# Convolution with its leaky step last and half of its column sums on ScalarE; routing with its step rows one batch behind

### What is the reference?

```python
x = x + conv(_ln_c(x), bias, up_filter, down_filter)   # x: (8, 512, 64, 64)
#   conv: y = upfirdn(x, up 2) + bias; y = where(y >= 0, y, 0.2 * y) * sqrt(2)
#         y = clip(y, -256, 256); y = upfirdn(y, down 2)
t = to_tokens(x)                                       # (8, 4096, 512)
t = t + moe(_ln_t(t), gate_w, gate_b, w1, w3, w2)      # 64 experts, 8 per token, 1024 slots each
#   moe: w, idx = gate(x2); pos = running count of each expert's tokens
#        xb[idx, pos] = x2 (dropped beyond slot 1023)
#        h = silu(xb @ w1) * (xb @ w3); y = sum over the 8 of w * (h @ w2)
x = from_tokens(t, x)
```

### Which lines change?

In the convolution the high half of `w` and `x` and the high half of `z` change places on ScalarE; `z_relu` and `z_leaky` stand last in each iteration and take lag 6 in place of 7; VectorE's clip comes first and its norm sums (bn_stats) late. VectorE makes sums of the even columns only; for each odd column ScalarE does a Copy and a Square, each with `accum_out`. GpSimd's `z` steps take lag 7 in place of 8. TensorE's order stays.

In the routing ScalarE makes the step rows of batch b-1 in iteration b, three tiles before and one after the square root; the normalised tokens `xn` are made on GpSimd. The step rows of the last batch follow in a block of their own.

```diff
 convolution, ScalarE
+            def part(n, k, u):
...
+                for f, func in enumerate((ACT.Copy, ACT.Square)):
+                    m = act.activation(odd_x[:, f], column(n, k, 1), func,
+                                       accum_out=odd[:, f, bass.ds(k // SPAN, 1), bass.ds(k % SPAN, 1)]
+                                       .rearrange("p a w -> p (a w)"))
+                m.then_inc(s_odd, 1)
             def lead(k, u, stats_too):
-                g, on = gated(k, 7)                                          # z_relu, first
-                        act.activation(zr[:, a:b], z_ps[:, a:b, 0:3 * UP], ACT.Relu, scale=0.2).then_inc(s_zr, 1)
                 g, on = gated(k, 5)
                     act.activation(VD[0][:, o].rearrange("p i a -> p a i"), v_ps[:, :, 0:2 * VW],
                                    ACT.Copy).then_inc(s_vh, 1)
+                g, on = gated(k, 7)                                          # moved up
+                    act.wait_ge(s_clip, g + 1)
+                    act.activation(ZD[0][:, o].rearrange("p a b -> p (a b)"), zk[:, o], ACT.Copy).then_inc(s_zh, 1)
+                g, on = gated(k, 9)                                          # before: after x_hi
+                    act.activation(WR[0][:, o], wr_ps[:, 0:(CG + 1) * H], ACT.Copy).then_inc(s_wh, 1)
                 if s == 0:
                         act.activation(XD[0][:, 1 - u // 2], xn[:, 1 - u // 2], ACT.Copy).then_inc(s_xh, 1)
-                ...                                                          # w high half, then z high half
+                g, on = gated(k, 0)
+                if on and stats_too:
+                    part(state["n"] + 1, g % G, u)
                 g, on = gated(k, 8)
                     act.activation(ZT16[:, s], Z16[:, s, :, 0:CG, MAIN:UP], ACT.Copy).then_inc(s_zt, 1)
+                g, on = gated(k, 6)                                          # z_relu, last
+                        act.activation(zr[:, a:b], z_ps[:, a:b, 0:3 * UP], ACT.Relu, scale=0.2).then_inc(s_zr, 1)
 convolution, VectorE, order of an iteration
-  part (two bn_stats), z_leaky (lag 7), v_lo (5), w_lo (9), clip (7), out (10)
+  clip (7), v_lo (5), out (10), w_lo (9), part (one bn_stats), z_leaky (6)
 routing, ScalarE
+            def past_tile(b, s, i):
+                if i == 0:
+                    act.wait_ge(s_dd, step(b, "edge"))
+                wait(act, s_oh, (b - 1) * TB + i + 1)
+                for k in range(TOPK):
+                    m = edge_row(act, s, i, k)
+                m.then_inc(s_ba, 1)
             def iteration(b, blk, q, s):
+                for i in range(TB - 1):
+                        past_tile(b - 1, 1 - s, i)
                 deviation(b + 1)
+                    past_tile(b - 1, 1 - s, TB - 1)
+                copied(b + 2, s)
+                x_hi(b, s)
                 scored(b + 1)
-                act.wait_ge(s_dd, step(b, "edge"))
-                for i in range(TB):
-                        m = act.activation(past_lo[:, i, k, 0:EDGES], edges16[:, 0:EDGES], ACT.Sign, bias=...)
-                normed(b + 1, 1 - s)
-                copied(b + 2, s)
 routing, GpSimd
+            def normed(b, s):
+                for i in range(TB):
+                    m = pool.tensor_scalar(xn[:, i], xt[:, s, i], mv[:, i, 0:1], rstd[:, i:i + 1], ALU.subtract, ALU.mult)
             def iteration(b, blk, q, s):
-                x_lo(b + 1, 1 - s)
+                x_lo(b, s)
+                normed(b + 1, 1 - s)
 routing, VectorE
+                past(0, 6)
                 dve.wait_ge(s_sg, b + 1)
```

More of the change, by code:

```diff
@@ L85, in conv_phase @@
         ring = sb("x_ring", [P, RING, W])
-        parts = sb("parts", [P, NCH, W, 6])
-        means2 = sb("means2", [P, NCH, W, 2])
+        parts = sb("parts", [P, NCH, W // 2, 6])
+        means2 = sb("means2", [P, NCH, W // 2, 2])
+        odd = sb("odd_sums", [P, 2, NCH, W // 2])
+        odd_x = sb("odd_x", [P, 2, SPAN * JG])
         sums = sb("sums", [P, 2, W])
@@ L116, in conv_phase @@
         s_zero, s_ld = sem("zeroed"), [sem("x_loaded_even"), sem("x_loaded_odd")]
-        s_part, s_sum = sem("parts_ready"), sem("sums_ready")
+        s_part, s_odd, s_sum = sem("parts_ready"), sem("odd_columns_summed"), sem("sums_ready")
         s_mom, s_momr, s_var, s_std, s_stat = (sem("moments_mm"), sem("moments_read"), sem("var_ready"),
@@ L163, in slot, with column @@
             return bass.ds((k % (2 * G)) * JG, n * JG)
+        def column(n, k, w):
+            return ring[:, bass.ds((n % 2) * PAIRS + (k // SPAN) * (SPAN * JG), SPAN * JG),
+                        bass.ds(k % SPAN * 2 + w, 1)].rearrange("p j w -> p (j w)")
         def x_loaded(eng, q):
@@ L241, in lead @@
             def lead(k, u, stats_too):
-                g, on = gated(k, 8)
-                s = u % 2
+                g, on = gated(k, 7)
+                s, o = u % 2, 1 - u % 2
                 if on:
@@ L246, in lead @@
                     wait(pool, s_wmm, g - 1)
-                    pool.tensor_tensor(ZD[1][:, s].rearrange("p a b -> p (a b)"), zk[:, s],
-                                       ZD[0][:, s].rearrange("p a b -> p (a b)"), ALU.subtract).then_inc(s_zl, 1)
+                    pool.tensor_tensor(ZD[1][:, o].rearrange("p a b -> p (a b)"), zk[:, o],
+                                       ZD[0][:, o].rearrange("p a b -> p (a b)"), ALU.subtract).then_inc(s_zl, 1)
                     pool.wait_ge(s_zl, g + 1)
-                    pool.tensor_tensor(ZC16[:, s], Z16[:, s, :, CG:CG + 1, MAIN:UP].broadcast_to([P, 2, CG, REM]),
+                    pool.tensor_tensor(ZC16[:, o], Z16[:, o, :, CG:CG + 1, MAIN:UP].broadcast_to([P, 2, CG, REM]),
                                        corner_mask.rearrange("p (a c r) -> p a c r", a=1, r=REM)
@@ L287, in _ @@
                 act.dma_start(b_col[r:r + CG, :], bias_cols).then_inc(s_bias, 16)
+            def part(n, k, u):
+                if u == 0:
+                    x_loaded(act, n * G + k // SPAN * SPAN + (SPAN - 1))
+                wait(act, s_odd, n * G + k)
+                for f, func in enumerate((ACT.Copy, ACT.Square)):
[3 more added lines that the diff above has]
+                m.then_inc(s_odd, 1)
             def boundary(n):
+                state["n"] = n
                 act.wait_ge(s_var, n + 1)
@@ L294, in lead @@
                 s, o = u % 2, 1 - u % 2
-                g, on = gated(k, 7)
[L296 to L299, removed]
-                        act.activation(zr[:, a:b], z_ps[:, a:b, 0:3 * UP], ACT.Relu, scale=0.2).then_inc(s_zr, 1)
                 g, on = gated(k, 5)
@@ L306, in lead @@
                                    ACT.Copy).then_inc(s_vh, 1)
+                g, on = gated(k, 7)
+                if on:
+                    act.wait_ge(s_clip, g + 1)
+                    wait(act, s_wmm, g - 1)
+                    wait(act, s_zc, g - 1)
+                    act.activation(ZD[0][:, o].rearrange("p a b -> p (a b)"), zk[:, o], ACT.Copy).then_inc(s_zh, 1)
+                g, on = gated(k, 9)
+                if on:
+                    act.wait_ge(s_wmm, g + 1)
+                    wait(act, s_omm, g - 1)
+                    act.activation(WR[0][:, o], wr_ps[:, 0:(CG + 1) * H], ACT.Copy).then_inc(s_wh, 1)
                 if s == 0:
@@ L328, in lead @@
                     act.activation(ZT16[:, s], Z16[:, s, :, 0:CG, MAIN:UP], ACT.Copy).then_inc(s_zt, 1)
+                g, on = gated(k, 6)
+                if on:
+                    for n, (a, b) in enumerate(PARTS_Z):
+                        act.wait_ge(s_zmm, 2 * g + n + 1)
+                        wait(act, s_zk, 2 * (g - 1) + n + 1)
+                        act.activation(zr[:, a:b], z_ps[:, a:b, 0:3 * UP], ACT.Relu, scale=0.2).then_inc(s_zr, 1)
+            state = {"n": -1}
+            for u in range(4):
+                part(0, u, u)
+            with act.Fori(1, G // 4) as i:
+                for u in range(4):
+                    part(0, i * 4 + u, u)
             over_groups(act, lead, boundary)
@@ L360, in part @@
                     x_loaded(dve, n * G + k // SPAN * SPAN + (SPAN - 1))
[L361 to L365, removed]
+                dve.bn_stats(parts[:, bass.ds(k // SPAN, 1), bass.ds(k % SPAN, 1), :].rearrange("p a w f -> p (a w f)"),
+                             column(n, k, 0)).then_inc(s_part, 1)
@@ L367, in boundary @@
             def boundary(n):
-                dve.wait_ge(s_part, (n + 1) * (NCH * W))
+                dve.wait_ge(s_part, (n + 1) * G)
                 dve.sem_inc(s_pass, 1)
+                dve.wait_ge(s_odd, (n + 1) * G)
+                dve.sem_inc(s_pass, 1)
+                by_parity = sums[:].rearrange("p a (w o) -> p a o w", o=2)
                 fields = parts[:].rearrange("p a w (o f) -> p a w o f", f=3)
                 mean, spread = fields[:, :, :, :, 1:2], fields[:, :, :, :, 2:3]
```

(113 more changed lines are left out.)

4 lines of the change are left out of this document (removed).

### What does the profiler show before the change?

The page is one execution under the profiler, slowest core; times in us unless marked ns, Lnnn a source line. Parts: engine busy times, 40 slices in busy tenths (PEclk is TensorE's granted clock), DMA queues, the critical chain, the costliest instruction groups (busy, mean ns, idle before and its releaser), DMA issues. The chain is left out here.

```text
span 6919.2 us, 180965 instructions
## 1 busy us (share of the span) xinstructions
PE 5461.1 (79%) x64000; PEld 3846.6 (56%) x64001; DVE 4341.0 (63%) x8947; ACT 3715.6 (54%) x6112; POOL 4134.2 (60%) x3009
## 2 busy tenths in 40 slices
PE   3787777787777778777654555499999999999984
PEld 2666666666666666666544444355555555555544
DVE  6777777777777777766556666455555444555531
ACT  2666666666666666666566666444444444444431
POOL 3777777777777777777311011156666666666641
PEclk9999999999999999999866666699999999999996
DMA  6322333223332332212322222378888888888868
GB/s 133 87 84 81 87 87 87 79 85 87 87 88 77 88 87 81 65 60 66 106 94 84 95 89 83 96 165 174 174 174 174 174 174 174 174 174 174 174 131 313
DMA packets 851877, 824.28 MB, mean 119 GB/s; under 512 B 570418, under 2 KB 637106, under 8 KB 851764
## 3 DMA queue, kind: packets, MB, share of 16 engines
q1 hardware_dynamic: 727840, 507.73, 24.7%
q0 software_dynamic: 122304, 314.64, 22.3%
q10 hardware_dynamic: 1620, 0.64, 0.0%
HBM read 382.47 MB, written 440.40 MB: 119 GB/s over the span
## 5 line engine op out<-in xcount | busy, mean ns | idle before, releaser
L247 POOL TENSOR_TENSOR z<-z_leaky,z 128x1242 f16<-128x1242 f32 x512 | 1263.8, 2468 | 663.5 <-ACT z L323 628.7
L323 ACT ACTIVATE z<-z_leaky 128x1242 f16<-128x1242 f32 x512 | 634.3, 1239 | 1142.5 <-DVE z_leaky L425 1142.5
L409 DVE SCALAR_TENSOR_TENSOR z_leaky<-z_ps,z_relu 128x828 f32<-128x828 f32 (+1 forms) x1024 | 775.8, 799 | 736.0 <-ACT z_relu L300 736.0
L1320 POOL DMA_INDIRECT tokens<-e_y,e_scatter_ids x512 | 797.7, 1558 | 627.6 <-ACT e_y L1366 510.5
L442 PE MATMUL z_ps<-c_up_cols_hi,v_hi 128*128 128x138 f16 (+1 forms) x5120 | 947.6, 230 | 0.0
L442 PE MATMUL z_ps<-c_up_cols_lo,v_hi 128*128 128x138 f16 (+1 forms) x5120 | 934.7, 224 | 0.0
L442 PE MATMUL z_ps<-c_up_cols_hi,v_lo 128*128 128x138 f16 (+1 forms) x5120 | 934.3, 224 | 0.0
L442 PE MATMUL w_ps<-c_down_main_hi,z 128*128 128x64 f16 x8192 | 446.9, 194 | 584.3 <-issue 430.8
L442 PEld LDWEIGHTS w_ps<-c_down_main_hi,z 128*128 128x128 f16 x8192 | 396.9, 98 | 726.1 <-issue 725.9
L1433 PE MATMUL e_h_ps<-e_xt_hi,e_w_hi 128*128 128x512 f16 x2048 | 776.9, 379 | 1.0 <-DVE e_xt_lo L1386 1.0
L1433 PE MATMUL e_h_ps<-e_xt_lo,e_w_hi 128*128 128x512 f16 x2048 | 777.0, 379 | 0.0
(11 more groups left out here) (229 smaller groups left out, 16130.3 us busy)
## 6 DMA issues: line engine op xcount, KB each, us to landing
e_w_f<-w_dram SPq DMA_DIRECT2D x192, 512.0 KB, 5.6
normed_rows<-zeros SPq DMA_DIRECT2D x132, 576.0 KB, 4.8
tokens<-zeros SPq DMA_DIRECT2D x132, 512.0 KB, 4.8
x_ring<-x_dram SPq DMA_DIRECT2D x128, 512.0 KB, 4.1
out_dram<-out_sb SPq DMA_DIRECT2D x512, 128.0 KB, 2.0
normed_rows<-r_rows SPq DMA_DIRECT2D x28, 1152.0 KB, 4.4
r_xs<-out_dram SPq DMA_DIRECT2D x31, 1024.0 KB, 5.2
tokens<-r_xt SPq DMA_DIRECT2D x28, 1024.0 KB, 6.5
```

Source lines behind the costliest of these rows:

```text
L247: pool.tensor_tensor(ZD[1][:, s].rearrange("p a b -> p (a b)"), zk[:, s], ZD[0][:, s].rearrange("p a b -> p (a b)"), ALU.subtract).then_in ...
L323: act.activation(ZD[0][:, o].rearrange("p a b -> p (a b)"), zk[:, o], ACT.Copy).then_inc(s_zh, 1)
L409: dve.scalar_tensor_tensor(out=zk[:, o, a * 3 * UP:b * 3 * UP].rearrange("p (a b) -> p a b", b=3 * UP), in0=z_ps[:, a:b, 0:3 * UP], scalar ...
L1320: pool.indirect_dma_start(xtok, bass.IndirectOffsetOnAxis(ap=scatter_ids[:, s, t:t + 1], axis=0), yb[:, s, t], None, compute_op=ALU.add).t ...
```

### How long did it take before?

| what | value |
|---|---|
| timed, median of 3 runs | 6913.89 us (6902.67 to 6919.34) |
| profiled execution, its own time | 6920.81 us |
| its span in the profile | 6919.2 us |
| PE, DVE, ACT, POOL busy, whole span | 79%, 63%, 54%, 60% |
| convolution, 1500 to 2000 us: PE, DVE, ACT, POOL busy | 396.68, 390.07, 321.76, 393.36 us of 500 |
| routing, 3500 to 4200 us: PE, DVE, ACT, POOL busy | 358.06, 425.64, 443.46, 77.39 us of 700 |
| TensorE's granted clock in these two stretches | 0.99, 0.64 |

### What did the forecast say?

The prediction took a ScalarE-VectorE ring to pace the convolution (6.33 us an iteration) and one serial ring the routing (36.5 us a batch). 6914 + 90 (convolution) - 250 (routing) gave about 6755 us, range 6620 to 6900 us.

### Faster or slower?

The kernel needs nearly the same time, 0.25% less.

The changed kernel takes 6895.35 us (median of 15 runs, 6887.66 to 6902.27), the kernel before 6913.04 us beside it: a ratio of 0.9975, 95% interval 0.9967 to 0.9983. It is about 18 us faster, where 159 us were forecast.

A forecast was written before the change was run, and what follows sets the result against it.

The forecast's parts named there:

- The sign: Whole kernel: forecast faster by over 0.3% with chance 0.84, within 0.3% 0.06, slower 0.10.
- The convolution is a ring of ScalarE and VectorE, and comes out about 90 us slower because the reads and w_hi enter it as v_lo and w_lo leave.: Convolution: ring of 6.33 us an iteration comes to 6.4 to 6.8 us; about 90 us slower.
- The last image, without reads: Convolution, last 64 groups: they have no sums and save about 25 us.
- the ring's low end: Convolution: lower bound of the ring's forecast length after the change, 6.4 us of 6.4 to 6.8 us.
- VectorE's saved bn_stats was hidden.: Convolution: the bn_stats taken off VectorE had been hidden in its wait; no size given.
- The routing's ring falls from 36.5 to about 27.5 us a batch and saves about 250 us.: Routing: one serial ring of 36.5 us a batch falls to about 27.5 us; 28 batches save about 250 us.
- The five terms: Routing ring: selection 14 us, last step tile 3.2, its listing 2, counts, positions and logits 5.5, scores and waits 2.5.
- Counts, positions and logits, 5.5 us.: Routing ring: counts on TensorE, then VectorE's positions and logits, stay in the ring at 5.5 us a batch.
- Selection, 14 us.: Routing ring: VectorE's selection to the variance stays in the ring at 14 us a batch.
- The last tile's listing, 2 us.: Routing ring: listing of the last step tile on TensorE stays in the ring at 2 us a batch.
- It ends slower if each read holds ScalarE for 0.9 us and GpSimd's xn slows the routing.: Convolution and routing: 540 us lost to reads, routing gives back only 150 us, about 7280 us; slower given 0.10.

### Why was the prediction wrong?

**The main cause of the outcome** is that work was put at the wrong moment in both halves: the convolution's half lost more by it than it could give, the routing's half more than it kept. In the convolution ScalarE and VectorE form a ring, a closed chain of instructions each of which waits for an earlier one, and its length is the time of an iteration. The two accumulating reads (the Copy and the Square) stand on ScalarE inside this ring, between the high half of `z` and `z_relu`. Moved alone to where ScalarE waits for VectorE's clip, ahead of the high half of `z`, they let the kernel take 6637.85 us in place of 6895.35 us (interval of its ratio to the kernel before 0.9581 to 0.9613). With the reads of the iterations left out altogether, so that later images take the first one's odd-column sums, it took 6632.36 us. With the reads moved, the convolution ends at 3185 us, where it ended at 3381 us before and at 3443 us after. So this place costs 257 us, and turns the convolution's gain into a loss of 62 us. In the routing, GpSimd's work slows VectorE beside it. With GpSimd's low half of the normalised tokens (`x_lo`) cut to 8 of 512 columns the kernel took 6820.83 us, 74.5 us less; with the normalised tokens (`xn`) made on ScalarE again as well it took 6786.87 us, 34 us less again. What is left, 79 us gained and 62 us lost, is the small difference measured. The sign came out as forecast only by this narrow margin.

Point by point:

- *The convolution is a ring of ScalarE and VectorE, and comes out about 90 us slower because the reads and w_hi enter it as v_lo and w_lo leave.* Right in mechanism and nearly in size: 62 us slower. The reads were put at 0.4 to 0.9 us and measured 0.81 us. Two terms were off and partly cancelled. The last image, without reads, ran at 5.50 us an iteration in place of 6.29 us and saved about 64 x 0.79 = 50 us, where 25 us were forecast. The reads for the first image, made ahead of the iterations, were put at nothing and cost 15 us: the first `z_leaky` started at 130.3 us in place of 115.5 us, and at 115.3 us with all sums back on VectorE. By the forecast's own terms the ring's low end is 6.3 us rather than 6.4 us, which changes nothing here.
- *VectorE's saved bn_stats was hidden.* Right before the change. Behind the change it is not: with the sums of both columns put back on VectorE, behind w_lo and ahead of z_leaky, the kernel took 6818.54 us and the iteration 6.45 us, as z_leaky then waited for VectorE itself.
- *The routing's ring falls from 36.5 to about 27.5 us a batch and saves about 250 us.* **This is the step that failed.** The ring's links were named rightly, but a batch took 33.7 us and the stage saved 79 us. Of the 171 us that are missing, runs put 74.5 us and 34 us down to GpSimd beside VectorE, and the traces about 41 us to the ends of the blocks. (The five terms add up to 27.2 us, not 27.5; that slip is small beside the miss.) The terms that were too small:
  - *Counts, positions and logits, 5.5 us.* The durations came from the kernel before, where GpSimd's `x_lo` ran while VectorE was idle or busy with other instructions. Now `x_lo` is released just ahead of `r_over`, VectorE's comparison of the positions with their limit, and `r_over` takes 3.05 us in the mean in place of 0.42 us. With `x_lo` cut to 8 of 512 columns it took 0.42 us again and the kernel 6820.83 us: 74.5 us, the largest single term.
  - *Selection, 14 us.* From its first instruction (`r_sg`) to the variance (`r_ve`) it took 15.5 us. `xn` on GpSimd lengthens VectorE's 32 rows of is_hi, from 337 to 374 ns each; taken away from GpSimd as well, it gave 34 us more.
  - *Nothing was put down for the end of a block of four batches.* Within a block the batches follow each other every 32.2 to 32.5 us, round a block's end as a rule after 36.8 and 35.6 us; six block ends make about 41 us. In the kernel before the steps are 35.6 to 37.1 us behind the first, with no rise there. At the block's end VectorE stands idle ahead of is_hi, 25.5 us in six times, where the program has its branch on the flag (the profile names no releaser), and then takes the list (five instructions, 3.6 us by their means). Before, ScalarE's 12.88 us of step rows ran beside this. The two traces show that the time now lies on the ring; that it is the branch and the list is argued from the order, and no run takes them out.
  - *The last tile's listing, 2 us.* It took 3.39 us for 16 products; 64 took 7.92 us before. TensorE had waited 5.11 us for ScalarE's last tile, as the windows below show with the granted clock. This was not tested by a run.
- *It ends slower if each read holds ScalarE for 0.9 us and GpSimd's xn slows the routing.* GpSimd did slow the routing, to a gain even below the 150 us named there, but more by `x_lo` (74.5 us), which this warning does not name, than by `xn` (34 us). The reads were shorter than that, about 0.4 us each. By the forecast's own terms such reads would lengthen an iteration by 1.36 us, not 1.2 us.

The windows of the listing: the kernel before (first), then the kernel after, its last tile, a stretch of its first three tiles (of the next batch), and the stretch with the wait ahead of the last tile. Behind the bounds and the length come busy PE and its count; behind POOL's busy time the granted clock.

```profile
3806.10:3813.90 7.80, 7.80 (x68) 6.62 (x67) 2.48 (x12) 1.49 (x2) 0.00 (x0) 0.91 0.56 219
```

```profile
3804.90:3808.20 3.30, 3.30 (x19) 2.37 (x20) 0.00 (x0) 3.30 (x2) 0.00 (x0) 0.54 0.00 0
3826.10:3831.60 5.50, 5.49 (x50) 4.56 (x47) 5.46 (x26) 2.10 (x4) 0.00 (x0) 1.00 0.43 162
3799.00:3804.80 5.80, 0.76 (x7) 0.42 (x5) 3.02 (x12) 3.48 (x10) 0.00 (x0) 1.00 0.00 1
```

The first three tiles ran at 2.4 GHz (granted clock 1.00). In the stretch ahead of the last tile TensorE was busy for 0.76 of 5.80 us, still at 1.00; the last tile, behind the wait, ran near 1.2 GHz (0.54). So here a stream of products cut in two by a wait went on at the lower level; no run takes the wait away to test it.

### What carries over to other kernels?

Work added to an engine with idle time is free only where the engine waits. The same two accumulating instructions in each iteration cost about 260 us between z's high half and z_relu (6895.35 against 6632.36 us without them), and about 5 us ahead of z's high half (6637.85 against 6632.36 us). When such a ring of two engines is changed, walk both engines' program order round it and place each added instruction ahead of the wait that ends last. And do not carry a duration over into a new order without asking which instruction of the engine beside it will now run at the same time.

### What did the runs show of the hardware?

- A VectorE instruction with two inputs in SBUF was held for most of a GpSimd tensor_tensor: r_over, 128x256, took 0.42 us with nothing on GpSimd beside it and up to 3.57 us beside the 4.05 us x_lo. r_pos, which reads one input from PSUM, took 0.42 us at 3808.89 us, while the same x_lo was running. The Trainium skill, GPSIMD Engine Reference, section Specifications, says that GpSimd shares its SBUF interfaces with VectorE and contends with VectorE instructions that have two SBUF inputs or run in a 2-port mode. The trace agrees for the two-input case, 2.6 us a batch.
- xn on GpSimd, a tensor_scalar with two per-partition scalars, took 9.11 us for four tiles of 128x512, or 2.3 us each (the median of all 116 tiles is 2.10 us). A two-input tensor_tensor of the same shape takes 1.27 us there in the convolution. ScalarE does one such xn tile in 0.80 us (four in 2.91 us, overlapped, in the kernel before).
- An activation with an accumulated output is two instructions on ScalarE: 0.41 us for 128 elements a partition, and 0.19 us for reading the accumulator. Overlapped, a pair holds the engine for 0.41 us (two pairs in 0.81 us).
